# Attention kernel: the output projection's products as singles between key tiles, and one semaphore for each load of its weights

**Trace summary.** The page is one execution under the profiler, slowest core; times in us unless marked ns, Lnnn a source line. Parts: engine busy times, 40 slices in busy tenths (PEclk is TensorE's granted clock), DMA queues, the critical chain, the costliest instruction groups (busy, mean ns, idle before and its releaser), DMA issues.

```text
span 1533.0 us, 23329 instructions; the slowest of 8 cores (1521.1 to 1533.0 us)
## 1 busy us (share of the span) xinstructions
PE 1230.9 (80%) x7782; PEld 565.9 (37%) x7782; DVE 823.3 (54%) x1689; ACT 858.4 (56%) x1095; POOL 47.9 (3%) x93
## 2 busy tenths in 40 slices
PE   0476999842499999968889998899989875999961
PEld 0243666631133333312223332233322333566651
DVE  3633588884321221235566566666666751476764
ACT  1333566631212112379999999999999313555541
POOL 0000000011000000000000000000000000000010
PEclk9978999975799999989999999999999987999996
DMA  9962267689700000340001112111111343257543
GB/s 180 256 114 42 56 131 132 148 137 169 152 1 1 0 1 0 77 118 1 1 29 35 35 38 60 39 52 49 35 35 35 79 115 89 58 115 157 120 121 100
DMA packets 172724, 119.34 MB, mean 78 GB/s; under 512 B 154663, under 2 KB 154663, under 8 KB 170816
## 3 DMA queue, kind: packets, MB, share of 16 engines
q1 hardware_dynamic: 160128, 68.71, 21.7%
q0 software_dynamic: 12480, 49.13, 13.3%
HBM read 70.47 MB, written 25.17 MB: 62 GB/s over the span
## 4 chain that ended last, share of the span: by engine, by line
PE 44%; ACT 24%; DMA 13%; issue 9%; DVE 4%; SPq 3%; DVEq 2%; ACTq 0%; POOL 0%; POOLq 0%
ACT PT L1107 22%; PE PS L471 10%; PE PS L453 9%; PE PS L876 8%; DMA f1hT<-f1hb 4%; PE PS L889 4%; PE PS L1015 3%; DMA XT<-xn 3%; DMA f2hT<-f2hb 2%; PE PS L484 2%; DMA wpf<-Wpj 2%; PE PS L1055 2%; SPq L803 2%; PE PS L879 1%; PE PS L1076 1%
## 5 line engine op out<-in xcount | busy, mean ns | idle before, releaser
L1107 ACT ACTIVATE PT<-PS,biasP 128x1024 bf16<-128x1024 f32 x512 | 519.3, 1175 | 49.4 <-PE PS L1055 49.3
L1055 PE MATMUL PS<-Q,K 64*128 64x512 bf16 x1024 | 202.9, 385 | 54.9 <-ACT PT L1107 52.1
L1076 PE MATMUL PS<-PT,vals 128*64 128x512 bf16 x1024 | 210.4, 407 | 10.8 <-DVE Wp L1007 10.1
L471 PE MATMUL PS<-f1hT,wcn 128*128 128x256 bf16 x768 | 104.1, 302 | 68.3 <-DMA f1hT<-f1hb 68.1
L453 PE MATMUL PS<-f1wcn,XT 128*128 128x512 bf16 x384 | 94.9, 387 | 50.5 <-DMA XT<-xn 50.5
L1055 PEld LDWEIGHTS PS<-Q,K 64*128 64x128 bf16 x1024 | 59.4, 93 | 188.1 <-issue 188.1
L471 PE MATMUL PS<-f2hT,wcn 128*128 128x256 bf16 x768 | 98.2, 291 | 28.5 <-DMA f2hT<-f2hb 28.2
L471 PEld LDWEIGHTS PS<-f1hT,wcn 128*128 128x128 bf16 x768 | 81.9, 108 | 89.4 <-issue 70.2
L1118 DVE RECIPROCAL rec<-rec 64x512 f32<-64x512 f32 x32 | 107.0, 3344 | 2.4
L1076 PEld LDWEIGHTS PS<-PT,vals 128*64 128x64 bf16 x1024 | 56.5, 106 | 128.8 <-issue 128.8
L1082 PE MATMUL PS<-PT,ones_c 128*32 128x512 bf16 x1024 | 103.3, 393 | 0.0
(11 more groups left out here) (175 smaller groups left out, 1416.0 us busy)
## 6 DMA issues: line engine op xcount, KB each, us to landing
f1xl<-xs POOLq DMA_DIRECT2D x16, 512.0 KB, 6.4
x1d<-f1xl POOLq DMA_DIRECT2D x16, 512.0 KB, 6.9
xr<-x1d SPq DMA_DIRECT2D x16, 512.0 KB, 3.3
x2d<-xr SPq DMA_DIRECT2D x16, 512.0 KB, 3.0
f2xl<-x2d POOLq DMA_DIRECT2D x16, 512.0 KB, 5.0
y<-f2xl POOLq DMA_DIRECT2D x16, 512.0 KB, 3.0
f1xl<-xs SPq DMA_DIRECT2D x8, 512.0 KB, 6.2
xlp<-xs SPq DMA_DIRECT2D x8, 512.0 KB, 22.5
```

Source lines behind the costliest of these rows:

```text
L471: mm = pe.matmul(PS[0:128, o:o + SL], wcn2[:, kc * 512 + m * 128:kc * 512 + (m + 1) * 128], hT[f][k % 4][:, kc * SL:(kc + 1) * SL], start= ...
L1055: mm = pe.matmul(PS[0:128, s0 + 512 * h:s0 + 512 * h + QBL], KB[kt // 4][64 * h:64 * h + 64, ko:ko + 128], QB[qb][64 * h:64 * h + 64, p * ...
L1076: pe.matmul(PS[64 * h:64 * h + 64, o:o + QBL], vals[:, v:v + 64], PT[(g - 2) % 4][:, h * QBL:(h + 1) * QBL], start=(kt == 0), stop=(kt == ...
L1107: act.activation(PT[g % 4][:], PS[0:128, s0:s0 + 1024], AF.Exp, bias=biasP[:, p:p + 1], scale=0.125).then_inc(sem("t_exp"), 1)
```

**Timings so far.**

| what | value |
|---|---|
| median of 3 runs | 1527.19 us (1524.39 to 1527.99) |
| the profiled execution's own time | 1534.53 us |
| its span (slowest core, core 1) | 1533.0 us |
| spans of the eight cores | 1521.1 to 1533.0 us |
| TensorE busy | 1230.9 us (80%) |
| ScalarE busy | 858.4 us (56%) |
| VectorE busy | 823.3 us (54%) |
| exponentials, L1107, of 512 | 519.3 us busy, 49.4 us idle ahead of them |
| attention in that span | about 639 to 1200 us |

**Reference program.**

```python
qkv = _lora_linear(x, W_qkv, b_qkv, A_qkv, B_qkv)
...
attn = jnp.einsum('bhnd,bhmd->bhnm', q, k) * HEAD_DIM ** (-0.5)
attn = jax.nn.softmax(attn, axis=-1)
out = jnp.einsum('bhnm,bhmd->bhnd', attn, v)
out = out.transpose(0, 2, 1, 3).reshape(B, N, C)
return _lora_linear(out, W_proj, b_proj, A_proj, B_proj)
...
# _lora_linear(x, W, b, A, Bm) = x @ W + b + x @ A @ Bm * 2
x = x + 0.5 * _L0_ffn_ref(_layernorm(x, axis=-1), ...)
x = x + _L0_attn_ref(_layernorm(x, axis=-1), ...)
x = x + 0.5 * _L0_ffn_ref(_layernorm(x, axis=-1), ...)
```

**Change tried.** The projection's eight products (pe_proj_part) stand one each after key tiles 2, 4, 5, 6, 8, 9, 10 and 12, not all at tile 10. They are summed in the other of the two free banks, that in which the previous pair's row sums stood; a new semaphore, t_sum, makes the first product wait for the addition that reads those. The wait for the projection's eviction (p_ev) moves from tile 0 to the first sums of the next pair, at tile 1. The small products of the second network's column sums (pe_gs) change to the free value bank. Each of the four loads of the projection's weights has its own semaphore, and a merge waits for the load that holds its part.

```diff
@@ -978,6 +978,7 @@
         dve.tensor_copy(biasP[:], PS[0:128, STB:STB + H // 2]).then_inc(sem("bd_bias"), 1)
 
     TASK = 10
+    SPREAD = {2: 0, 4: 1, 5: 2, 6: 3, 8: 4, 9: 5, 10: 6, 12: 7}
 
     def pv_bank(pp):
         return 2048 + 1024 * (pp % 2)
@@ -999,7 +1000,7 @@
                       Bp_sb[0:8, half * 512:(half + 1) * 512], start=True, stop=True).then_inc(sem("wb_mm"), 1)
 
     def dve_merge(dve, kc):
-        dve.wait_ge(sem("wpf"), 16 * 4)
+        dve.wait_ge(sem("wpf%d" % (kc // 2)), 16)
         for half in range(2):
             o = free_bank(kc) + 512 * half
             to = kc * D + half * 512
@@ -1007,14 +1008,18 @@
             dve.scalar_tensor_tensor(Wp[:, to:to + 512], PS[0:128, o:o + 512], 2.0, wpf[:, to:to + 512],
                                      ALU.mult, ALU.add).then_inc(sem("wb"), 1)
 
-    def pe_proj(pe, gi, o):
+    def pe_proj_part(pe, gi, o, kc):
 
         t, half = divmod(gi, 2)
         qb, tt = divmod(t, 4)
+        mm = pe.matmul(PS[0:128, o:o + 512], QB[qb][:, kc * QBL + tt * TL:kc * QBL + (tt + 1) * TL],
+                       Wp[:, kc * D + half * 512:kc * D + (half + 1) * 512], start=(kc == 0), stop=(kc == CH - 1))
+        if kc == CH - 1:
+            mm.then_inc(sem("p_mm"), 1)
+
+    def pe_proj(pe, gi, o):
         for kc in range(CH):
-            mm = pe.matmul(PS[0:128, o:o + 512], QB[qb][:, kc * QBL + tt * TL:kc * QBL + (tt + 1) * TL],
-                           Wp[:, kc * D + half * 512:kc * D + (half + 1) * 512], start=(kc == 0), stop=(kc == CH - 1))
-        mm.then_inc(sem("p_mm"), 1)
+            pe_proj_part(pe, gi, o, kc)
 
     def dve_proj(dve, gi, o):
 
@@ -1066,8 +1071,6 @@
                     pe.wait_ge(sem("t_norm"), pp - 1)
                 if 1 <= pp <= 8:
                     pe.wait_ge(sem("wb"), 2 * pp)
-                if pp >= 9:
-                    pe.wait_ge(sem("p_ev"), pp - 8)
                 if pp and gs_of(pp - 1) is not None:
                     pe.wait_ge(sem("gcv"), gs_of(pp - 1) + 1)
             o = pv_bank(pp)
@@ -1076,6 +1079,8 @@
                 pe.matmul(PS[64 * h:64 * h + 64, o:o + QBL], vals[:, v:v + 64],
                           PT[(g - 2) % 4][:, h * QBL:(h + 1) * QBL], start=(kt == 0), stop=(kt == KT - 1),
                           tile_position=(0, 64 * h))
+            if kt == 1 and pp >= 9:
+                pe.wait_ge(sem("p_ev"), pp - 8)
             if kt % 2 == 1:
                 for i in range(4):
                     h = i % 2
@@ -1084,18 +1089,19 @@
                                    start=(kt == 1), stop=(kt == KT - 1), tile_position=(0, 32 * i))
             if kt == KT - 1:
                 mm.then_inc(sem("t_pv"), 1)
-            if kt == TASK:
-                if pp:
-                    pe.wait_ge(sem("t_norm"), pp)
-                if pp < CH:
-                    pe_merge(pe, pp)
-                else:
-                    if pp == CH:
-                        pe.wait_ge(sem("wb"), 2 * CH)
-                    if gs_of(pp) is not None:
-                        pe.wait_ge(sem("f2ap"), gs_of(pp) + 1)
-                        pe_gs(pe, xn3[gs_of(pp) % 2], free_bank(pp) + 512)
-                    pe_proj(pe, pp - CH, free_bank(pp))
+            if kt == TASK and pp:
+                pe.wait_ge(sem("t_norm"), pp)
+            if kt == TASK and pp < CH:
+                pe_merge(pe, pp)
+            if kt == TASK and gs_of(pp) is not None:
+                pe.wait_ge(sem("f2ap"), gs_of(pp) + 1)
+                pe_gs(pe, xn3[gs_of(pp) % 2], free_bank(pp))
+            if pp >= CH and kt in SPREAD:
+                if kt == 2:
+                    pe.wait_ge(sem("t_sum"), pp)
+                if pp == CH:
+                    pe.wait_ge(sem("wb"), 2 * CH)
+                pe_proj_part(pe, pp - CH, free_bank(pp) + 512, SPREAD[kt])
 
     def act_attn(act):
         act.wait_ge(sem("bd_bias"), 1)
@@ -1113,7 +1119,7 @@
         dve.wait_ge(sem("t_pv"), pp + 1)
         dve.tensor_copy(r[0:64], PS[64:128, o + 512:o + 512 + QBL])
         dve.drain()
-        dve.tensor_tensor(r[0:64], r[0:64], PS[0:64, o + 512:o + 512 + QBL], ALU.add)
+        dve.tensor_tensor(r[0:64], r[0:64], PS[0:64, o + 512:o + 512 + QBL], ALU.add).then_inc(sem("t_sum"), 1)
         dve.drain()
         dve.reciprocal(r[0:64], r[0:64])
         dve.drain()
@@ -1131,10 +1137,10 @@
                 dve_merge(dve, pp)
             else:
                 if gs_of(pp) is not None:
-                    t, o = gs_of(pp), free_bank(pp) + 512
+                    t, o = gs_of(pp), free_bank(pp)
                     dve.wait_ge(sem("gs"), NT + t + 1)
                     dve.tensor_copy(gcs[:, t * CH:(t + 1) * CH], PS[0:128, o:o + CH]).then_inc(sem("gcv"), 1)
-                dve_proj(dve, pp - CH, free_bank(pp))
+                dve_proj(dve, pp - CH, free_bank(pp) + 512)
             if pp in (5, 7):
                 dve_neg(dve, "f2", pp // 2 - 2)
         dve_norm(dve, NPP - 1)
@@ -1171,7 +1177,7 @@
             sp_ffn(sp, "f1")
             sp.wait_ge(sem("o_mm"), 24 * NQB)
             for q in range(4):
-                sp.dma_start(wpf[:, q * 2048:(q + 1) * 2048], Wpj[:, q * 2048:(q + 1) * 2048]).then_inc(sem("wpf"), 16)
+                sp.dma_start(wpf[:, q * 2048:(q + 1) * 2048], Wpj[:, q * 2048:(q + 1) * 2048]).then_inc(sem("wpf%d" % q), 16)
             sp.dma_start(BP[:], bpr).then_inc(sem("BP"), 16)
             sp.dma_start(B1["f2"][:], b1r).then_inc(sem("f2B1"), 16)
             load_x1(sp, 0)
```

**Outcome.** New time over old: 1.0136, so slower.

The change made the kernel slower: 1551.07 us median against 1527.34 us, a ratio of 1.0136, 95% interval 1.0113 to 1.0159. The forecast was 1515 us, range 1506 to 1520. In some executions the cores of one die ran slower throughout: the ratios and intervals leave these out, and the medians are over all executions but for one experiment, where three such of ten would shift it (1517.04 us with them, 1513.97 without).

What follows compares the result with a forecast made beforehand. ScalarE's exponentials bound the attention stage, idle only where TensorE brings no scores. From 1527.2 us, 11 come off for the loads and 1 for the projection (29 - 26 - 2), giving 1515 us, range 1506 to 1520.

Steps and rivals of the forecast that it cites:

- The bound: Attention stage: ScalarE sets the pace, sixteen exponentials a pair in 16.22 us, and stands still only where TensorE brings no scores.
- The loads: First merge, ScalarE's hole before 669.93: it needs only the first of four weight loads, so 11.0 us come off.
- The wait for the sums: Even pairs' first product at tile 2 waits for VectorE's addition; ScalarE loses 2.4 us, over 11 pairs 26.
- The chain behind it: VectorE after an odd pair: residual and statistics come first, the addition ends 8.3 us after the last product is seen.
- What follows a wait: Even pairs, behind the wait for the sums: the forecast counted 2.4 us a pair and nothing for a slow TensorE afterwards.
- Single products: Projection's eight products in the key tiles: about 0.23 us each singly, mostly fitting in the room ScalarE's work leaves.
- The sum: Projection's holes in ScalarE: 29 us before, less 26 for even pairs and 2 for the last, a gain of about 1.

Runs made afterwards that it cites:

- one experiment: Changed kernel, but in even pairs from the tenth on the eight products stand after key tiles 4, 5, 6, 8, 9, 10, 12, 13: 1513.97 us, ratio 0.9925.
- the products from tile 6: Changed kernel, but in even pairs from the tenth on the eight products stand after key tiles 6, 7, 8, 10, 11, 12, 14, 15: 1517.89 us, ratio 0.9929.

**Why the prediction was wrong.**

**The main cause of the slowdown.** The first single product of a pair writes the bank of the previous pair's row sums, so it cannot start until VectorE has added them. After every odd pair VectorE first does the residual and the statistics, so TensorE stood 3.1 us in each of 11 even pairs (34.1 us), and behind each wait its clock fell to 0.50 of full speed. With VectorE's order changed, sums ahead of statistics, and the small products of the column sums at a later tile, the wait fell to 4.2 us in all and the time from 1551.07 to 1503.01 us. That single products as such were the cause is excluded by that run, in which they stood at the same tiles.

**The bound.** The prediction said that ScalarE's exponentials set the pace and that time is lost only where scores come late. Right: 11.8 us more idle and 5.7 more busy there are the 17.5 us by which the attention grew. The busy time grew too: an exponential that stands alone between holes takes 1.11 us, while in an unbroken row one takes 160.82/159 = 1.01, and the rows of 29 behind the holes took 29.96 to 30.18 us, 1.03 to 1.04 each with the small gaps in them.

**The loads.** Waiting for one load of four was to take off 11.0 us. Right: with this part alone the kernel took 1516.51 us, 0.77% less than before.

**The wait for the sums.** The prediction found it and worked out a wait of 2.8 us and a first hole of 2.4 us in 11 pairs, 26 in all. Measured were 3.1 us and 31.7/11 = 2.9 us, 31.7 in all: right in kind, a fifth too small. The chain behind it was exact, 8.3 us from the eviction to the end of the addition.

**What follows a wait, the step that failed.** The prediction's sum counted the first hole at each wait and put what comes behind it at nothing. The prediction had itself read two holes of 0.54 us behind the 10 us wait of the kernel before, while TensorE was slow. The clock fell after each of the 11 waits: around one of them the granted clock was 1.00 before, 0.50 two microseconds after TensorE resumed, and 0.93 to 1.00 from then on; the stretches of 3 to 4 us behind the other ten show 0.50 to 0.72, and each holds a microsecond at 0.50. Score products took 0.61 us in place of 0.39. The holes behind the first ones add up to 15.5 us. When the first product came two tiles later, which cut the wait to 1.1 us, the clock stayed at 1.00 in 9 of 11 pairs, the time was 1513.97 us, and in those nine about 0.36 us of small holes was left per pair. By that, as an estimate, some 11.5 of the 15.5 us are the clock's, about 1.05 us behind each wait, and the sum had none of it. The kernel before had a row on this, behind its 10 us wait near 660 us (busy time of five engines, then granted clock, DMA share, GB/s):

```profile
668.00:674.00 6.00, 5.35 (x24) 1.20 (x24) 5.39 (x5) 3.34 (x3) 0.00 (x0) 0.50 0.07 27
```

It had no row on a wait of three microseconds.

**Single products.** They were to cost 0.23 us each, as in the block. Between a group of value or sum products and a group of scores one takes 0.32 to 0.33 us more of TensorE's time. The kernel after, sums, product and scores:

```profile
1019.90 0.40 PE L1087 MATMUL PS<-PT,ones_c 128*32 128x512 bf16 x4
...
1020.24 0.39 PE L1015 MATMUL PS<-Wp,Q 128*128 128x512 bf16 x1
...
1020.56 0.39 PE L1060 MATMUL PS<-Q,K 64*128 64x512 bf16 x2
```

Two of the eight stand in odd tiles, which hold the row sums too, and overfill them by a little: in the kernel after the scores of such a tile and the next start 1.31 us apart (1019.25 to 1020.56), against 1.01 us for an exponential. With VectorE's order changed and the wait all but gone, two pairs still lost about 0.6 to 0.8 us, some 8 over the stage; the prediction's sum had none of it. That the odd tiles are what loses it is argued from this spacing and was not tried.

**The sum.** For the projection's part it set 29.1 us of holes before against 26 and 2 for the last pair after, a gain of 1. Measured between about the same exponentials, from the hole ahead of the 166th of the kernel after to the end of the last, that part took 378.7 us before and 409.7 after. Its 347 exponentials need 350.5 us at 1.01 each, so some 28 us were lost before and 59 after. The 59 are 31.7 of first holes, 5.7 more than forecast; 15.5 of smaller holes behind them; and 12 in rows that run slower than 1.01, from restarts and crowded tiles. The last two stood at nothing in the sum. So the gain of 1 became a loss of 31. The part ahead of it took 13.6 us less: the 11 us of the loads and two projection holes that fell there before. This leaves the 17.5.

**What stays open.** The split between wait and clock is read from the holes of two kernels; no run held the wait at 3 us with the clock kept up. Waits of 1.1 us left the clock alone in most pairs and not in all: it fell in two of 11, after waits of 1.09 and 1.44 us, while behind another of 1.09 it stayed at 1.00. It also fell in two of 11 with the products from tile 6, where TensorE waited 1.29 and 1.55 us for the normalization. What tells these apart was not tried.

**What to carry to other kernels.**

When work is moved into a buffer that another engine still reads, follow that engine's whole fixed order from what releases it: a freed buffer is only as early as the slowest item queued ahead of the read, here 6.8 us of residual and statistics in every second pair. If the moved work must stay where it is, look first at whether the reading engine can do the release ahead of its own long work. Here that was worth 48 us (1551.07 to 1503.01). And price a new stall of the matrix engine at the stall plus the slow stretch behind it, whenever the trace already shows a fallen clock after an idle time: here 3.1 us of wait and, by the estimate above, about 1 us behind it.

**What was not expected of the hardware.**

A TensorE idle time of 3.1 us (2.9 to 3.5 us, 11 times) brought the clock to 0.50 each time, with matmuls of 0.61 in place of 0.39 us for some three microseconds; about 1.1 us of idle left it at 1.00 in 9 of 11 pairs. And a full-size product of 512 columns between tiled groups moves its neighbours 0.32 to 0.33 us further apart, against 0.23 for each of eight in a row.
